# A count matrix built inside the message pass instead of behind it

## The chip, the cores and the metric

The kernel runs on one core of a Trainium2 chip. The metric is the time of one execution on the device in microseconds. The engines are TensorE (PE, with PEld for its weight loads), VectorE (DVE), ScalarE (ACT), GpSimd (POOL) and SyncE (SP, here only for transfers); each runs its own list of instructions in order, and they wait for each other by semaphores.

## The reference

Two graph layers over 12,500 nodes and 412,500 edges, sorted by their destination `dst`.

```python
# layer 0, a message network
msg_in = concat([x[src], edge_attr], -1)          # 128 + 32 features
h = gelu(layernorm(msg_in @ W1 + b1, g1, be1))    # 256 wide
agg = segment_sum(h @ W2 + b2, dst)
u = gelu(layernorm(concat([x, agg], -1) @ Wu + bu, gu, beu))
x = layernorm(x + (u + x))
# layer 1, two graph convolutions
deg = segment_sum(1, concat(dst, all nodes));  dinv = 1 / sqrt(deg)
for W, b, g, be in two layers:
    h = relu(batchnorm(segment_sum((h @ W)[src] * dinv[src] * dinv[dst], dst) + b, g, be))
x = layernorm(x + (h + x))
```

The convolutions need, for each pair (source, destination), how often that edge occurs. It depends on `src` and `dst` alone, is the same for both convolutions, and is what this case calls the count matrix.

## The kernel before

**Stages, in order.** `prepare` (folded weights, the lowest destination of each group), `node_table` (a table row of 320 numbers for each node), `message_pass` (the messages of layer 0, summed into `acc` in HBM), `edge_codes` (a code for each edge), `count_edges` (the count matrix), `node_update`, and then for each of the two convolutions `conv_table`, `conv_pass`, `leftover` and `batch_norm`; `last_norm` ends it. Between stages all engines meet.

**The message pass** goes in 404 steps over groups of 1,024 edges, which are 8 tiles of 128 edges, one edge to a partition. `ring_steps` writes four steps (k = 0 to 3) as one loop body; buffers have four slots (RING). The tiles of a step form four chunks of two tiles. A group s goes through the engines so:
- SyncE loads the source indices and the edge features of a group (L491 to L495), three groups ahead at most.
- GpSimd gathers 8 times 128 table rows into `msg_rows` (L510), as soon as the slot's old rows have been used (`scaled`).
- TensorE multiplies the edge features with `wm` into `msg_ps_e` (L526, `edge_part`). `ea_t` holds four tiles on its 128 partitions, 32 features each; `wm` has four copies that are zero but in one tile's 32 rows. `msg_ps_e` has two buffers, so chunk c waits until VectorE has joined chunk c - 2 (`joined`). An fp32 product is two instructions.
- VectorE adds them to the gathered rows (L569, `join`, one instruction for a chunk), computes the variance (L575 to L587), and for each pair of groups the inverse root by Newton steps (L593 to L617).
- Two steps later the rows of group s are scaled and shifted: chunks 0 and 1 by VectorE (L632), chunks 2 and 3 by ScalarE's `multiply` (L736) and then VectorE's `shift` (L642); ScalarE applies the gelu (L745).
- TensorE sums them by destination with a one-hot matrix of 64 columns (L538, `segment_sum`; the one-hot is VectorE's L623, `place`), chunks 0 and 1 three steps and chunks 2 and 3 four steps after the join. VectorE adds the sum to a window of 64 nodes (L439), which ScalarE loads from and stores to `acc` (L426, L433), one after the other, since windows overlap.

The order of the work on each engine is written by hand. TensorE's step is `edge_part` of chunks 0 and 1, `segment_sum` of chunks 2 and 3 of s - 4, `edge_part` of chunks 2 and 3, `segment_sum` of chunks 0 and 1 of s - 3. VectorE has an even step (k = 0, 2), which contains the Newton steps of a pair, and an odd one (k = 1, 3). In an even step ScalarE's order is store, multiply, load, gelu; in an odd one multiply, store, load, gelu.

`iota` and `be1`, constants of VectorE's instructions, are held in PSUM (`msg_ps_const`).

**The code of an edge** (`edge_codes`) is the block of 128 nodes of its source times 11, plus its destination's distance from the lowest one of its pair of tiles (0 to 10), or -1 where that does not fit. `row_of` is the source's place within the block. So the counts of a pair of tiles are a matrix of 128 rows (place) by 1,089 columns (99 blocks by 11).

**`count_edges`** goes over 2,112 tiles in 96 parts of 22. For each tile VectorE writes a one-hot of 128 columns from `row_of` (L872) and one of 1,089 columns from `code` (L874), both bf16 from an fp16 ramp, into four slots. TensorE multiplies them in three products of 363 columns, two tiles added up in PSUM (L888), two sets of banks. ScalarE writes each pair's 1,089 columns into `count_held` (L899). For each 22 tiles SyncE stores `count_held` to HBM (L910), two buffers in turn.

## Time and profile before

| | us |
|---|---|
| median of 3 runs | 9619.18 (9608.14 to 9620.71) |
| the profiled execution | 9592.34 |
| its span, first to last instruction | 9590.6 |
| messages: first to last join's start | 200.8 to 4243.3 |
| counting stretch | 4318.14 to 5618.7 (last store issued) |
| busy in the span: PE, DVE, ACT, POOL | 8143.0, 5702.8, 3012.0, 5279.7 |

In a timeline a row gives start, duration, engine, line and operation, what it writes and reads, and in brackets the idle time of the engine before it and what ended that. `x8` means eight like instructions merged into one row. On VectorE and ScalarE an instruction is listed for somewhat longer than it holds up the next one, so the distance between two starts is what an instruction costs its engine.

### The profile page before, as it was taken

How to read it: one execution, taken by the hardware profiler on the slowest of the kernel's cores; microseconds unless marked ns; L12 is line 12 of the kernel's file. 1: busy time of each engine (PE TensorE's matmuls, PEld its weight loads, DVE VectorE, ACT ScalarE, POOL GpSimd, SP SyncE). 2: the span in 40 equal slices, each digit the busy share in tenths (PEclk: the TensorE clock that was granted, in tenths of full speed). 3: DMA queues.
4: the chain of work that ended last, by engine and by line, in shares of the span. 5: the costliest groups of instructions: out<-in, count | busy, mean ns of one | idle time of the engine just before them, and what ended most of it. 6: DMA issues, size and time to landing. Idle time of an engine off the chain costs nothing. (4 is left out here: it accounts for less than half of the span.)

```text
span 9590.6 us, 175483 instructions
## 1 busy us (share of the span) xinstructions
PE 8143.0 (85%) x42333; PEld 4404.2 (46%) x42333; DVE 5702.8 (59%) x16860; ACT 3012.0 (31%) x4832; POOL 5279.7 (55%) x5564
## 2 busy tenths in 40 slices
PE   5888888888888888868888876999999489999982
PEld 3544445554554545534444453444444244444441
DVE  5888888888888888879999975111111221111114
ACT  2333333333333333329999953000000010000002
POOL 1777777777777777750000003766666256666650
PEclk8999999999999999989999998999999799999995
DMA  6666666666666666654555555877777477877783
GB/s 200 171 171 171 171 171 171 171 171 171 171 171 171 171 171 171 171 134 212 222 226 228 222 215 181 259 251 254 253 248 249 103 251 249 256 249 248 248 223 101
DMA packets 1010088, 1922.26 MB, mean 200 GB/s; under 512 B 242342, under 2 KB 843679, under 8 KB 996512
## 3 DMA queue, kind: packets, MB, share of 16 engines
q1 hardware_dynamic: 620614, 1075.64, 32.6%
q0 software_dynamic: 266496, 757.95, 29.2%
q10 hardware_dynamic: 122560, 83.43, 2.8%
q8 instruction: 222, 3.64, 0.2%
q14 instruction: 196, 1.61, 0.0%
HBM read 1535.57 MB, written 380.84 MB: 200 GB/s over the span
## 5 line engine op out<-in xcount | busy, mean ns | idle before, releaser
L987 POOL DMA_INDIRECT conv_rows<-conv_table,conv_idx x2304 | 2204.0, 957 | 2797.2 <-DMA conv_idx<-in_src 1753.8
L510 POOL DMA_INDIRECT msg_rows<-table,msg_idx x3232 | 3056.2, 946 | 987.9 <-issue 883.5
L1022 PE MATMUL conv_ps_dense<-conv_adj,split 128*128 128x484 bf16 x14112 | 3021.4, 373 | 143.1 <-DMA conv_adj<-counts 75.0
L526 PE MATMUL msg_ps_e<-wm,msg_ea_t 128*128 128x288 f32 x6464 | 1986.5, 448 | 574.2 <-DVE msg_rows L569 557.0
L1022 PEld LDWEIGHTS conv_ps_dense<-conv_adj,split 128*128 128x128 bf16 x14112 | 1350.3, 97 | 1687.5 <-issue 143.1
L526 PEld LDWEIGHTS msg_ps_e<-wm,msg_ea_t 128*128 128x128 f32 x6464 | 1198.3, 200 | 1298.9 <-DVE msg_rows L569 880.6
L538 PE MATMUL msg_ps_sum<-msg_hid,msg_onehot 128*64 128x257 f32 x6464 | 1609.6, 392 | 11.5 <-ACT msg_hid L745 11.5
L569 DVE TENSOR_TENSOR msg_rows<-msg_rows,msg_ps_e 128x576 f32<-128x576 f32 x1616 | 1213.7, 751 | 638.3 <-DMA msg_rows<-table,msg_idx 529.0
L1045 DVE TENSOR_TENSOR cols<-cols,conv_ps_dense 128x11 f32 x2112 | 353.4, 167 | 1931.9 <-DVE cols L1045 1300.2
L888 PE MATMUL count_ps<-count_marks,count_rows 128*128 128x363 bf16 x6336 | 1143.7, 320 | 204.5 <-ACT count_held L899 151.8
L899 ACT ACTIVATE count_held<-count_ps 128x1089 bf16<-128x1089 f32 x1056 | 1184.7, 1178 | 168.4 <-PE count_ps L888 164.7
L745 ACT ACTIVATE msg_hid<-msg_hid 128x512 f32<-128x512 f32 x1616 | 884.3, 618 | 971.3 <-DVE msg_hid L642 971.3
L538 PEld LDWEIGHTS msg_ps_sum<-msg_hid,msg_onehot 128*64 128x64 f32 x6464 | 832.0, 139 | 758.1 <-issue 337.8
L736 ACT ACTIVATE msg_hid<-msg_rows,msg_rstd 128x256 f32<-128x256 f32 x1616 | 685.8, 495 | 1527.5 <-DVE msg_rstd L617 1516.9
L1623 ACT ACTIVATE cols<-cols,colc 128x896 f32<-128x896 f32 x28 | 29.2, 1041 | 3503.5 <-DVE cols L1630 3503.5
L874 DVE TENSOR_SCALAR count_marks<-ramp,code 128x1089 bf16<-128x1089 f16 x2112 | 1059.9, 502 | 0.1
L888 PEld LDWEIGHTS count_ps<-count_marks,count_rows 128*128 128x128 bf16 x6336 | 534.8, 98 | 813.4 <-DVE count_marks L874 557.4
L632 DVE SCALAR_TENSOR_TENSOR msg_hid<-msg_rows,msg_rstd,msg_ps_const 128x256 f32<-128x256 f32 x1616 | 717.5, 476 | 7.1
L872 DVE TENSOR_SCALAR count_rows<-ramp,row_of 128x128 bf16<-128x128 f16 x2112 | 526.9, 249 | 35.0 <-PEq L144 2.7
L642 DVE TENSOR_TENSOR msg_hid<-msg_hid,msg_ps_const 128x512 f32<-128x512 f32 x808 | 533.4, 681 | 1.6 <-ACT msg_hid L736 1.3
L1045 DVE TENSOR_TENSOR cols<-cols,conv_ps_near 128x64 f32 x288 | 63.9, 222 | 745.5 <-PE conv_ps_near L1009 487.5
L623 DVE TENSOR_TENSOR msg_onehot<-msg_ps_const,place 128x512 f32<-128x512 f32 x404 | 274.1, 678 | 0.0
(212 smaller groups left out, 3277.0 us busy)
## 6 DMA issues: line engine op xcount, KB each, us to landing
conv_adj<-counts SPq DMA_DIRECT2D x1344, 423.5 KB
counts<-count_held SPq DMA_DIRECT2D x96, 2964.5 KB, 8.6
msg_ea_t<-in_ea_t SPq DMA_DIRECT2D x404, 128.0 KB
msg_ea_n<-in_ea_n SPq DMA_DIRECT2D x404, 128.0 KB
msg_rows<-table,msg_idx POOLq DMA_INDIRECT x3232, 3.3
conv_rows<-conv_table,conv_idx POOLq DMA_INDIRECT x2304
msg_window<-acc ACTq DMA_DIRECT2D x404, 64.2 KB
acc<-msg_window ACTq DMA_DIRECT2D x404, 64.2 KB
```

The costliest lines, as they stand in the source:

```text
L510: nc.gpsimd.indirect_dma_start(rows[:, k, t, :], None, m["table"], bass.IndirectOffsetOnAxis(idx[:, k * TG + t:k * TG + t + 1], axis=0)).t ...
L526: last = nc.tensor.matmul(ps_e[:, c % 2, j, 0:TV], ea_t[:, k, t // QK, :], m["wm"][:, t % QK, :], start=True, stop=True)
L538: ins = nc.tensor.matmul(ps_sum[k % 2][0:WIN, 0:HC], onehot[:, k, t, :], hid[:, k, t, :], start=(t == 0), stop=(t == TG - 1))
L569: nc.vector.tensor_tensor(r, r, ps_e[:, c % 2, :, 0:TV], ALU.add).then_inc(joined, 1)
L632: ins = nc.vector.scalar_tensor_tensor(out=hid[:, k, t, 0:H], in0=rows[:, k, t, 0:H], scalar=rstd[:, k % 2, t:t + 1], in1=be1, op0=ALU.mul ...
L736: ins = nc.scalar.activation(hid[:, k, t, 0:H], rows[:, k, t, 0:H], ACT.Identity, scale=rstd[:, k % 2, t:t + 1])
L745: nc.scalar.activation(h, h, ACT.Gelu).then_inc(activated, 1)
L874: nc.vector.tensor_scalar(marks[:, k, :], m["ramp"][:, :], code[:, bass.ds(n, 1)], None, ALU.is_equal).then_inc(marked, 1)
L888: last = nc.tensor.matmul(ps[:, bank, c, 0:MW], rows[:, k, :], marks[:, k, c * MW:(c + 1) * MW], start=(t % 2 == 0), stop=(t % 2 == 1))
L899: nc.scalar.activation(held[:, h, :, j * SLOTS:(j + 1) * SLOTS].rearrange("p (c b) s -> p c b s", c=3), ps[:, (h * SUB + j) % 2, :, 0:MW]. ...
L987: nc.gpsimd.indirect_dma_start(rows[:, r, t, :], None, m["conv_table"][layer], bass.IndirectOffsetOnAxis(idx[:, r * TG + t:r * TG + t + 1] ...
L1022: last = nc.tensor.matmul(ps_dense[k][:, 0:dense], m["split"][:, c * CH_B + b, q * D:(q + 1) * D], adj[:, n % A_RING, :, :, b * SW:(b + 1) ...
```

## The change

`count_edges` is gone as a stage. `edge_codes` runs before the message pass, and the counting is written into the message pass's steps. One loop of four steps takes 22 tiles, so 101 loops have 2,222; the 110 beyond the real ones have code -1 and count nothing.
- **VectorE:** at the end of an even step `mark_rows` writes the one-hots of the places, for 12 (k = 0) or 10 (k = 2) tiles in one instruction, with `ramp_row` in PSUM as one operand. At the end of each step `mark_codes` writes the one-hots of the codes, tile by tile as before, for 3, 3, 3 and 2 pairs of tiles (k = 0 to 3). Before each it waits until TensorE has counted what the slot held.
- **TensorE:** the pairs marked in one step are counted in the next one. A count group is one third (363 columns) of a pair: two products. The 9 groups (6 for the batch of two pairs) are spread over the step, 2, 2, 1, 2, 1 and 1 between the parts of `edge_part` and `segment_sum`. `ps_count` has two banks; group n waits until group n - 2 is evicted.
- **ScalarE:** evicts each third by itself (363 columns), 2 groups at the start of its step, 3 behind an odd step's multiply and ahead of the store, 4 behind the store and ahead of an even step's multiply.
- **SyncE:** one store of the counts in each loop, behind the edge loads of the fourth step. For the two buffers the loop body of SyncE and ScalarE is written for eight steps (`double_ring_steps`).
- To make room in SBUF and PSUM: `wm` is one copy, and `edge_part` multiplies 32 partitions of `ea_t` with the same 32 of `wm`; the window and its PSUM bank are shared by two groups, one on partitions 0 to 63 and one on 64 to 127; `place_first` is gone; `row_of` is fp16; the weights of `prepare` are freed earlier.

```diff
-def count_edges(nc, sh, m):          # the whole stage, L846 to L914
...
@@ message_pass @@
-        ps_sum = [ctx.enter_context(nc.psum_tensor(f"msg_ps_sum{k}", [P, 512], F32)) for k in range(2)]
+        ps_both = ctx.enter_context(nc.psum_tensor("msg_ps_sum", [P, 512], F32))
+        ps_sum = [ps_both[h * WIN:(h + 1) * WIN, 0:HC] for h in range(2)]
+        ps_count = ctx.enter_context(nc.psum_tensor("msg_ps_count", [P, 2, 512], F32))
+        row_marks = sb("msg_row_marks", [P, CT, P], BF16)
+        code_marks = sb("msg_code_marks", [P, MARKS, 2, MB * SLOTS], BF16)
+        counts = sb("msg_counts", [P, 2, MB, SW], BF16)
@@ SyncE @@
+            def keep_counts(done, h, at):
+                sp.wait_ge(evicted, done * (3 * SUB))
+                carry(sp, m["went"][2])
+                sp.dma_start(m["counts"][h][bass.ds(at, 1), :, :].rearrange("o p w -> p (o w)"),
+                             counts[:, h, 0:sh.NT, :].rearrange("p b w -> p (b w)")).then_inc(counts_out[h], 16)
+                if k == RING - 1 and not isinstance(s, int):
+                    keep_counts(i, 1 - h, at if h else at - 1)
@@ TensorE @@
-                        last = nc.tensor.matmul(ps_e[:, c % 2, j, 0:TV], ea_t[:, k, t // QK, :], m["wm"][:, t % QK, :],
+                        r = slice(t % QK * ED, (t % QK + 1) * ED)
+                        last = nc.tensor.matmul(ps_e[:, c % 2, j, 0:TV], ea_t[r, k, t // QK, :], m["wm"][r, :],
+            def count(i, k, first, last):
+                for n in range(PAIRS_OF[k][0] * 3 + first, min(PAIRS_OF[k][0] * 3 + last, PAIRS_OF[k][-1] * 3 + 3)):
+                    p, c = divmod(n, 3)
+                    if c == 0:
+                        pe.wait_ge(marked, i * CT + (2 * p + 2))
+                    if n == 0:
+                        wait_for(pe, evicted, i * (3 * SUB))
+                    elif n >= 2:
+                        pe.wait_ge(evicted, i * (3 * SUB) + (n - 1))
+                    for j in range(2):
+                        ins = nc.tensor.matmul(ps_count[:, n % 2, 0:MW], row_marks[:, 2 * p + j, :],
+                                               code_marks[:, p - PAIRS_OF[k][0], j, c * MW:(c + 1) * MW],
+                                               start=(j == 0), stop=(j == 1))
+                    ins.then_inc(counted, 1)
             def step(s, i, k):
                 edge_part(s, i, k, (0, 1))
+                count_part(0, 2)
                 if not isinstance(s, int):
-                    segment_sum(s - 4, k, (2, 3))
+                    segment_sum(s - 4, k, (2, ))
+                count_part(2, 4)
+                if not isinstance(s, int):
+                    segment_sum(s - 4, k, (3, ))
+                count_part(4, 5)
                 edge_part(s, i, k, (2, 3))
+                count_part(5, 7)
                 if not isinstance(s, int) or s >= 3:
-                    segment_sum(s - 3, (k - 3) % RING, (0, 1))
+                    segment_sum(s - 3, (k - 3) % RING, (0, ))
+                count_part(7, 8)
+                if not isinstance(s, int) or s >= 3:
+                    segment_sum(s - 3, (k - 3) % RING, (1, ))
+                count_part(8, 9)
@@ VectorE @@
+            def mark_rows(i, k):
+                first, last = ROW_BATCH[k]
+                if not (isinstance(i, int) and i == 0):
+                    dve.wait_ge(counted, i * (3 * SUB) - (3 * SUB - last // 2 * 3))
+                n = last - first
+                nc.vector.tensor_tensor(row_marks[:, first:last, :], ramp_row[:, None, :].broadcast_to([P, n, P]),
+                                        m["row_of"][:, bass.ds(i * CT + first, n)][:, :, None].broadcast_to([P, n, P]),
+                                        ALU.is_equal)
+            def mark_codes(i, k):
+                for n, p in enumerate(PAIRS_OF[k]):
+                    if k >= 1:
+                        dve.wait_ge(counted, i * (3 * SUB) + (3 * PAIRS_OF[k - 1][n] + 3))
+                    elif not (isinstance(i, int) and i == 0):
+                        before = PAIRS_OF[3][n] if n < 2 else PAIRS_OF[2][n]
+                        dve.wait_ge(counted, i * (3 * SUB) - (3 * SUB - 3 * before - 3))
+                    for j in range(2):
+                        nc.vector.tensor_scalar(code_marks[:, n, j, :], m["ramp"][:, :],
+                                                m["code"][:, bass.ds(i * CT + (2 * p + j), 1)], None,
+                                                ALU.is_equal).then_inc(marked, 1)
@@ even_step, at its end @@
                 for c in range(DVE_CH, NC_CH):
                     shift(s - 2, (k - 2) % RING, c)
+                mark_rows(i, k)
+                mark_codes(i, k)
@@ odd_step, at its end @@
                 var_eps(s, k)
+                mark_codes(i, k)
@@ ScalarE @@
+            def evict(i, k, h, at, first, last):
+                for n in range(PAIRS_OF[k][0] * 3 + first, min(PAIRS_OF[k][0] * 3 + last, PAIRS_OF[k][-1] * 3 + 3)):
+                    p, c = divmod(n, 3)
+                    if n == 0:
+                        act.wait_ge(counts_out[h], at * 16 + 16)
+                    act.wait_ge(counted, i * (3 * SUB) + (n + 1))
+                    nc.scalar.activation(
+                        counts[:, h, c * BANK_B:(c + 1) * BANK_B, p * SLOTS:(p + 1) * SLOTS],
+                        ps_count[:, n % 2, 0:MW].rearrange("p (b s) -> p b s", s=SLOTS), ACT.Copy).then_inc(evicted, 1)
+                evict_part(0, 2)
                 if k % 2 and (not isinstance(s, int) or s >= 2):
                     multiply(s - 2, (k - 2) % RING, pair)
+                evict_part(2, 5)
                 if not isinstance(s, int):
-                    store(act, s - 4)
+                    store(act, s - 4, k)
+                evict_part(5, 9)
                 if k % 2 == 0 and (not isinstance(s, int) or s >= 2):
                     multiply(s - 2, (k - 2) % RING, pair)
```

## Rows read from the trace of the kernel before

**Rows 1.** Busy time of stretches: us (count) per engine, granted clock, queues' share, GB/s.

```profile
480.00:3840.00 3360.00, 2900.81 (x10759) 1682.09 (x10759) 2759.98 (x7392) 1275.66 (x2688) 2541.39 (x2689) 0.96 0.62 171
4400.00:5500.00 1100.00, 966.62 (x5369) 452.52 (x5368) 1071.48 (x3580) 1001.42 (x896) 0.00 (x0) 1.00 0.53 224
...
6000.00:6240.00 240.00, 236.82 (x1571) 117.48 (x1570) 45.10 (x199) 0.00 (x0) 173.20 (x181) 0.99 0.81 259
```

**Rows 2.** Timeline of GpSimd, a message step: start, us, work, [idle before].

```profile
2009.56 0.94 POOL L510 DMA_INDIRECT msg_rows<-table,msg_idx  x1 [0.30 <-issue]
2010.80 0.95 POOL L510 DMA_INDIRECT msg_rows<-table,msg_idx  x1 [0.30 <-issue]
```

**Rows 3.** The page's costliest groups: busy, mean ns, idle before.

```profile
L510 POOL DMA_INDIRECT msg_rows<-table,msg_idx x3232 | 3056.2, 946 | 987.9 <-issue 883.5
...
L899 ACT ACTIVATE count_held<-count_ps 128x1089 bf16<-128x1089 f32 x1056 | 1184.7, 1178 | 168.4 <-PE count_ps L888 164.7
```

**Rows 4.** The join's line: min/median/max ns, first and last start.

```profile
L569 DVE TENSOR_TENSOR msg_rows<-msg_rows,msg_ps_e x1616: 737/753/756, 200.8 to 4243.3; 128x576 f32<-128x576 f32 x180
```

**Rows 5.** VectorE's waits, 480 to 3840 us: total, times, longest.

```profile
DVE msg_rows L569 <- DMA msg_rows<-table,msg_idx: 425.8, 458, 2.3
DVE msg_rows L569 <- PE msg_ps_e L526: 59.2, 91, 1.6
...
DVE msg_window L439 <- PE msg_ps_sum L538: 27.6, 67, 0.9
```

**Rows 6.** Timeline at the start and behind the end of the counting stretch.

```profile
4318.14 0.26 DVE L872 TENSOR_SCALAR count_rows<-ramp,row_of 128x128 bf16<-128x128 f16 x1 [2.71 <-PEq L144]
...
5628.29 0.40 SPq L1260 DMA_DIRECT2D upd_sums<-acc  x1
```

**Rows 7.** Issues of transfers, 4400 to 5500 us: count, size, us to landing.

```profile
counts<-count_held SPq DMA_DIRECT2D x82, 2964.5 KB, 8.6
```

**Rows 8.** Timelines of VectorE, TensorE and ScalarE in the counting stretch.

```profile
4800.33 0.50 DVE L874 TENSOR_SCALAR count_marks<-ramp,code 128x1089 bf16<-128x1089 f16 x1
4800.74 0.24 DVE L872 TENSOR_SCALAR count_rows<-ramp,row_of 128x128 bf16<-128x128 f16 x1
...
4801.25 2.17 PE L888 MATMUL count_ps<-count_marks,count_rows 128*128 128x363 bf16 x12 [0.30 <-ACT count_held L899]
...
4799.94 2.24 ACT L899 ACTIVATE count_held<-count_ps 128x1089 bf16<-128x1089 f32 x2 [0.23 <-PE count_ps L888]
```

**Rows 9.** Timeline of VectorE, even step's end and odd step.

```profile
2010.12 0.38 DVE L587 TENSOR_SCALAR msg_var<-msg_dot 128x8 f32<-128x8 f32 x1
...
2013.63 0.75 DVE L569 TENSOR_TENSOR msg_rows<-msg_rows,msg_ps_e 128x576 f32<-128x576 f32 x1
2014.29 0.47 DVE L632 SCALAR_TENSOR_TENSOR msg_hid<-msg_rows,msg_rstd,msg_ps_const 128x256 f32<-128x256 f32 x1
...
2015.74 0.41 DVE L439 TENSOR_TENSOR msg_window<-msg_window,msg_ps_sum 64x257 f32<-64x257 f32 x1
2016.07 0.68 DVE L623 TENSOR_TENSOR msg_onehot<-msg_ps_const,place 128x512 f32<-128x512 f32 x1
2016.67 0.47 DVE L632 SCALAR_TENSOR_TENSOR msg_hid<-msg_rows,msg_rstd,msg_ps_const 128x256 f32<-128x256 f32 x1
2017.06 0.74 DVE L569 TENSOR_TENSOR msg_rows<-msg_rows,msg_ps_e 128x576 f32<-128x576 f32 x1
```

**Rows 10.** Line L587: min/median/max ns, first and last start.

```profile
L587 DVE TENSOR_SCALAR msg_var<-msg_dot x404: 158/172/422, 209.5 to 4246.2; 128x8 f32<-128x8 f32 x135
```

**Rows 11.** Timeline of TensorE in a message step.

```profile
2001.76 1.95 PE L538 MATMUL msg_ps_sum<-msg_hid,msg_onehot 128*64 128x257 f32 x8
2003.65 2.21 PE L526 MATMUL msg_ps_e<-wm,msg_ea_t 128*128 128x288 f32 x8
2005.78 1.95 PE L538 MATMUL msg_ps_sum<-msg_hid,msg_onehot 128*64 128x257 f32 x8
```

**Rows 12.** Line L526: min/median/max ns, first and last start.

```profile
L526 PE MATMUL msg_ps_e<-wm,msg_ea_t x6464: 406/406/849, 194.8 to 4239.3; 128*128 128x288 f32 x196
```

201 lines of the change are left out of this document (84 added, 117 removed).

## The prediction

> **What bounds the kernel now.** I read four views in this order. First the busy time of stretches: there is a message stretch and after it a separate counting stretch [rows 1]. In 3,360 us of messages VectorE (82%) and TensorE (86%) are both busy nearly all the time and ScalarE for 38%, which says nothing yet about what ends a step. Second, GpSimd's own timeline: a gather starts every 1.25 us (2009.56, 2010.80), 0.94 us of it listed as work, and the next one comes after 0.30 us in which it waits for nothing but its own issue [rows 2]. There are 3,232 of them [rows 3]; 404 steps of 8 at 1.252 us are 404 x 10.014 = 4,046 us, and the first and last join stand 4,042 us apart [rows 4]. So the step is the gathers' issue, 10.01 us. Third, VectorE's waits: in 3,360 us (83.9 loops of four steps) it waited 425.8 us for gathered rows, 59.2 and 27.6 us for TensorE [rows 5]. That is 6.1 us in each 40.06 us; its own work is 34.0 us in four steps. Fourth, the counting stretch: from the first row mark at 4318.14 to the first transfer of the next stage at 5628.29, 1,310 us [rows 6], with VectorE 97%, ScalarE 91% and GpSimd 0% busy [rows 1].
>
> The trade is therefore clear: 1,310 us go, and VectorE, which has 6.1 us free per four steps, gets more than that to do.
>
> **What is removed.** The counting stretch with its end. What it ends with (a store landing 8.6 us after its issue [rows 7]) falls into the message stretch's own tail of segment sums and window adds behind the last join. The code computation moves ahead of the message stretch and costs what it did. I take 1,305 us. The copy of place falls away and wm's fill shrinks, once each, in front of the messages; I count nothing for them (0 to 5 us gained). The window now alternates between two halves of 64 partitions, with the same transfers, additions and waits in the same places of their queues: nothing.
>
> **What VectorE gets.** In four steps there are now 22 tiles (101 loops make 2,222, of which 2,112 are real). Each needs a code mark of 1,089 elements: 4800.33 to 4800.74 is 0.41 us between starts [rows 8], so 22 x 0.415 = 9.1 us. The row marks become two instructions of 12 and 10 times 128 elements, with one operand in PSUM. No row has this size; the nearest are the window add (257 elements, 2015.74 to 2016.07, 0.33 us) and the one-hot (512 elements, also PSUM, 2016.07 to 2016.67, 0.60 us) [rows 9]. Their slope is 1.06 ns an element with 0.06 us fixed, so 1.69 + 1.42 = 3.1 us. (At the counting stretch's price, 22 x 0.16 us, it would be 3.5.) Sum: 34.0 + 9.1 + 3.1 = 46.2 us in four steps, 11.55 a step, over the gathers' 10.01. GpSimd then has 6 us of slack in four steps and VectorE becomes the bound. This is the floor.
>
> **The port.** One row shows VectorE held up by a gather. The small L587 takes 0.172 us at the median but 0.422 at most [rows 10]. The instance at 2010.12 took 0.38 us and ended at 2010.50, the moment at which the gather from 2009.56 (0.94 us) ended [rows 9, 2]. It is an SBUF to SBUF tensor_scalar, the kind of the code marks; none of those has run beside gathers in this trace. So a gather takes something that this kind needs for about its last 0.25 us. Bounds: nothing, if the gathers give way, and 22 x 0.25 = 5.5 us. 9.1 us of marks meet about 6 or 7 gathers, each costing at most 0.25: I take 1.6 us. What GpSimd loses in turn (a wait of at most one mark, 0.4 us, some seven times, 3 us) fits into its 6 us. Sum: 47.8.
>
> The Trainium skill (SBUF — State Buffer, § Who interferes with whom) says more: VectorE in a two-port mode and GpSimd exclude each other for a whole instruction, whichever came first. By the whole 0.94 us of a gather each mark would wait up to four times longer; L587's longest wait of 0.25 us speaks against holding that long. It is a rival below.
>
> **What TensorE gets.** Eight edge products are listed with 2.21 us, one takes 0.406 [rows 11, 12]: a spacing of (2.21 - 0.406)/7 = 0.258 us. From 2003.65 the sums follow at 2005.78, so the change costs 2.13 - 7 x 0.258 = 0.32 us, 0.07 more than a spacing. With the same change the eight sums (2001.76 to 2003.65) have (1.89 - 0.32)/7 = 0.225 us, and I take 0.08 for any change [rows 11]. Counts: 12 in 2.17 us with the last one's end [rows 8], so below 0.18; I take 0.17 us. A step is now 16 x 0.258 + 16 x 0.225 + 16.5 x 0.17 + 12 changes x 0.08 = 11.5 us against VectorE's 11.95. That is little room, and the order within a step decides. Counts wait for marks that stand last in VectorE's step, and edge chunks 2 and 3 stand behind five of the nine count groups and two segment sums. From the first count to edge chunk 2: 10 counts 1.7, 8 sums 1.8, 4 edge products 1.0, five changes 0.4, hand-over about 0.2: 5.1 us. The first pair of marks is done 1.7 us before VectorE's step ends (four more marks), in the batch of two pairs only 0.8 us before. So chunk 2 is there 3.4 us into the next step, or 4.3. VectorE wants it after two joins (0.66 each, 2013.63 to 2014.29), the window add 0.33, the one-hot 0.60 and some small ones: at 2.7 us in an even step, and at 3.4 in an odd one with its three scales of 0.39 (2016.67 to 2017.06) [rows 9]. The odd steps just hold; the two even ones wait 0.7 and 1.6 us, less 0.1 for marks stretched by the port: 2.1 us. Bounds: 0, and 1.5 us in every step, 6. Here something is queued behind each wait: behind a late mark both the segment sums and the edge products of TensorE, and for these VectorE's joins.
>
> The products of 32 rows (ea_t and wm now cut to 32 partitions) I leave at 0.258: the same 288 columns are streamed. No row has such a form. The Trainium skill (TensorEngine Tiling (Array Packing), § Key Properties) says that tiles of 32 rows can work in parallel, and that a change of mode drains the engine. The trace agrees with the second by its 0.08 us. The first is a rival.
>
> **What ScalarE gets.** 33 evictions of 363 elements: two of 1,089 are listed with 2.24 us and one takes 1.18 [rows 8, 3], 1.06 us from start to start. A third of that is 0.35; with a fixed part I take 0.40 (the whole 1.06 would be the other end), 13 us in four steps beside 0.38 x 40.06 = 15 [rows 1]. It isn't the bound, but in an even step its multiply stands behind the last eviction, which waits for the ninth count group: 9.5 us after the first one, 7.6 into the step, so multiply starts near 8.2 and its first pair is ready at 9.0, where VectorE wants it at about 8.7. I take 0.5 us (0 to 2).
>
> **Transfers.** A count store of 2,964.5 KB leaves every four steps [rows 7]. In the counting stretch 82 of them in 1,100 us hold 0.53 of the queues, 7.1 us each; the messages hold 0.62 x 40.06 = 24.9 us [rows 1, 7]. Together 32 us in 50.8, a share of 0.63; 0.81 was reached elsewhere [rows 1]. So not the bound, but windows and gathers come later while a store runs: 0.4 us (0 to 2). SyncE issues one transfer more in four steps, behind the edge loads of the fourth; it waits for evictions that end in the loop's first step, which is about where SyncE then stands, as its loads run three steps ahead; the next loads are not due before a step later, so the wait costs nothing.
>
> **The sum.** 46.2 + 1.6 + 2.1 + 0.5 + 0.4 = 50.8 us in four steps, 101 times 5,131 us. Against the profiled execution of 9,592 us: - 4,046 - 1,305 + 5,131 = 9,372. The median of the runs shown is 27 us above that execution, so 9,400 us, 2.3% faster. Break-even is at 53.0 us in four steps; each microsecond there is 101 us of the time.
>
> **Rivals.**
> A. The covers hold: waits and port cost 1 to 2 us in four steps, 47.2 to 48.3, 9,035 to 9,150 us. For it: TensorE's 11.5 is below VectorE's step on average. Against: the early edge chunks are tied to the last marks.
> B. The loop of marks, counts and edge chunk 2 becomes the bound, slower than before. Its place is the even step's third join. The pieces above, with some 0.5 us more at each of TensorE's waits for an eviction and for marks, give 13.4 us a step or more, 53.5 to 55 in four, 9,670 to 9,820 us. It decides as soon as VectorE's waits for TensorE pass 5 us in four steps. For it: TensorE has only 0.4 us of room a step and is in order. Against: VectorE's rising time also gives TensorE more.
> C. The port is held for a whole gather: each of the seven gathers beside marks costs 0.9 us and not 0.25, 4.7 us more, 55.5, 9,870 us. Against it stands the 0.25.
> D. Edge products run in parallel, half their time: chunk 2 is 0.5 us earlier and TensorE 2 us a step lighter; waits fall by 1.5 to 2 us, 49.0, 9,220 us.
>
> **How the numbers follow.** Chances: forecast (49.5 to 52.7 us) 0.44, A 0.10, D 0.15, B 0.20, C 0.06, and 0.05 for within 0.2% of before, which is about what a measurement of this kernel can tell. Faster 0.69, same 0.05, slower 0.26. The range takes in D, the near half of A and more than half of B: 48.0 to 54.1 us, 9,120 to 9,730; the forecast's own is 9,270 to 9,590.
>
> **What would show it.** Right: gathers with waits for VectorE of about 5 to 6 us in four steps; code marks of mean duration above 0.50 us, some up to 0.75; VectorE waiting at the third join for TensorE in even steps, 1 to 2 us, hardly in odd ones; four steps 49.5 to 52.7 us; the stages after unchanged. Wrong, if VectorE has hardly a wait (A), if TensorE has none and VectorE's joins wait in every step (B), if marks take over 1 us (C), or if two edge products start nearer than 0.2 us (D).

## The result, and the profile after

The changed kernel takes 9,803.3 us (median of 4 runs, 9,799.7 to 9,805.1); beside it the kernel before took 9,619.9 us. The ratio is 1.0196, 95% interval 1.0184 to 1.0209: 2% slower, where 2.3% faster was forecast. The profiled execution spans 9,803.3 us.

The page's costliest groups of the changed kernel (columns: busy us, mean ns of one, idle time before them and what ended it):

```profile
L545 POOL DMA_INDIRECT msg_rows<-table,msg_idx x3232 | 3279.2, 1015 | 2216.7 <-DVE msg_hid L711 913.7
...
L590 PE MATMUL msg_ps_count<-msg_code_marks,msg_row_marks 128*128 128x363 bf16 x6666 | 1667.4, 365 | 1518.4 <-DVE msg_code_marks L736 1371.4
...
L638 DVE TENSOR_TENSOR msg_rows<-msg_rows,msg_ps_e 128x576 f32<-128x576 f32 x1616 | 1204.7, 746 | 40.8 <-PE msg_ps_e L562 25.7
...
L736 DVE TENSOR_SCALAR msg_code_marks<-ramp,code 128x1089 bf16<-128x1089 f16 x2222 | 968.9, 506 | 8.6
...
L562 PE MATMUL msg_ps_e<-wm,msg_ea_t 32*128 32x288 f32 x6464 | 627.3, 455 | 55.9 <-DMA msg_ea_n<-in_ea_n 47.0
L453 DVE TENSOR_TENSOR msg_window<-msg_window,msg_ps_sum 64x257 f32<-64x257 f32 x404 | 170.3, 421 | 853.5 <-PE msg_ps_sum L574 838.1
```

The last row is the result. The window add idled 853.5 us, 838.1 of it for TensorE's segment sums: 8.3 us in each of 101 loops of four steps. Before, VectorE waited for these sums 27.6 us in 83.9 loops [rows 5]. The joins, where the waits were forecast, idled 40.8 us in all. GpSimd now waits for VectorE, which was forecast, but 13.2 us in each loop (913.7 us for L711 and 422.5 us for L701 in 101 loops) and not 5 to 6.

The busy time of a stretch of the messages (the columns of [rows 1]):

```profile
480.00:5300.00 4820.00, 3493.14 (x17108) 1409.30 (x17106) 3998.58 (x9885) 2718.27 (x5740) 2865.64 (x2825) 0.87 0.59 181
```

VectorE is busy for 83% of it, hardly more than the 82% of before, ScalarE for 56%, and the granted TensorE clock has come down from 0.96 to 0.87. From here on "the loop" is the mean time of four steps between first joins in the message stretch: 40.0 us before, 54.6 us after. The two stages end (first transfer of the next one) at 5,792.0 us instead of 5,628.3 [rows 6]. I come back to the other 49 us.

TensorE's timeline in one odd step (start, duration, work, [idle before]):

```profile
2011.34 0.77 PE L562 MATMUL msg_ps_e<-wm,msg_ea_t 32*128 32x288 f32 x8
2016.77 1.39 PE L590 MATMUL msg_ps_count<-msg_code_marks,msg_row_marks 128*128 128x363 bf16 x4 [4.66 <-DVE msg_code_marks L736]
2018.09 1.98 PE L574 MATMUL msg_ps_sum<-msg_hid,msg_onehot 128*64 128x257 f32 x4
2020.00 1.40 PE L590 MATMUL msg_ps_count<-msg_code_marks,msg_row_marks 128*128 128x363 bf16 x4
2021.32 1.61 PE L574 MATMUL msg_ps_sum<-msg_hid,msg_onehot 128*64 128x257 f32 x4
2022.87 0.48 PE L590 MATMUL msg_ps_count<-msg_code_marks,msg_row_marks 128*128 128x363 bf16 x2
2023.28 0.77 PE L562 MATMUL msg_ps_e<-wm,msg_ea_t 32*128 32x288 f32 x8
```

and VectorE's beside it:

```profile
2018.21 0.74 DVE L638 TENSOR_TENSOR msg_rows<-msg_rows,msg_ps_e 128x576 f32<-128x576 f32 x1
...
2019.93 0.47 DVE L701 SCALAR_TENSOR_TENSOR msg_hid<-msg_rows,msg_rstd,msg_ps_const 128x256 f32<-128x256 f32 x1
2023.07 0.43 DVE L453 TENSOR_TENSOR msg_window<-msg_window,msg_ps_sum 64x257 f32<-64x257 f32 x1 [2.67 <-PE msg_ps_sum L574]
```

Read it so. TensorE has nothing to do from 2012.11 to 2016.77, as its next instruction is a count group whose marks come last in VectorE's step. Then four count groups and two segment sums follow; the second sum (chunk 3) ends at 2022.9, and only this releases the window add, which VectorE reached at 2020.40. It also shows a second thing: four count products take 1.39 us here and 0.79 elsewhere in the same trace, four sums 1.98 instead of 1.08. After the idle stretch TensorE works at the lower level of its clock (1.2 GHz): the granted clock is 1.00 from 2007 to 2012 and 0.54 from 2016.77 to 2022.87. From 2022.87 on, where two count products take 0.48 us again, it is 1.00, which is 2.4 GHz.

Lastly ScalarE's timeline where its loop body of eight steps begins anew, and one of the page's two instruction queues (packets, MB, share), after and then before:

```profile
2032.32 0.89 ACT L854 ACTIVATE msg_counts<-msg_ps_count 128x363 bf16<-128x363 f32 x2 [0.93 <-issue]
2035.25 0.89 ACT L854 ACTIVATE msg_counts<-msg_ps_count 128x363 bf16<-128x363 f32 x2 [2.04 <-issue]
...
q14 instruction: 462, 3.78, 0.1%
```

```profile
q14 instruction: 196, 1.61, 0.0%
```

ScalarE stands for 2.0 us without waiting for any engine, 266 more instruction packets are fetched in the whole run, and this one step in eight takes 16.5 us on the mean where its twin four steps away takes 14.8. The steps behind it win most of that back: a loop that begins so takes 54.9 us and the other one 54.4.

### The profile page after: what moved, and what is told of

Read it like the earlier page. It is cut to its first block and busy times, and to the rows that moved or that the text cites. A ratio compares the mean times of both kernels' runs of the same rounds, so it can differ in the third digit from the quotient of the medians.

```text
span 9803.3 us, 178473 instructions
## 1 busy us (share of the span) xinstructions
PE 7510.0 (77%) x42663; PEld 3458.9 (35%) x42663; DVE 5688.4 (58%) x15055; ACT 3402.2 (35%) x7109; POOL 5499.4 (56%) x5563
## 5 line engine op out<-in xcount | busy, mean ns | idle before, releaser
L545 POOL DMA_INDIRECT msg_rows<-table,msg_idx x3232 | 3279.2, 1015 | 2216.7 <-DVE msg_hid L711 913.7
L590 PE MATMUL msg_ps_count<-msg_code_marks,msg_row_marks 128*128 128x363 bf16 x6666 | 1667.4, 365 | 1518.4 <-DVE msg_code_marks L736 1371.4
L854 ACT ACTIVATE msg_counts<-msg_ps_count 128x363 bf16<-128x363 f32 x3333 | 1596.8, 504 | 1900.3 <-PE msg_ps_count L590 1774.7
L574 PE MATMUL msg_ps_sum<-msg_hid,msg_onehot 128*64 128x257 f32 x6464 | 1976.9, 437 | 14.4 <-ACT msg_hid L843 14.4
L590 PEld LDWEIGHTS msg_ps_count<-msg_code_marks,msg_row_marks 128*128 128x128 bf16 x6666 | 504.7, 106 | 2732.7 <-issue 1820.4
L638 DVE TENSOR_TENSOR msg_rows<-msg_rows,msg_ps_e 128x576 f32<-128x576 f32 x1616 | 1204.7, 746 | 40.8 <-PE msg_ps_e L562 25.7
L736 DVE TENSOR_SCALAR msg_code_marks<-ramp,code 128x1089 bf16<-128x1089 f16 x2222 | 968.9, 506 | 8.6
L701 DVE SCALAR_TENSOR_TENSOR msg_hid<-msg_rows,msg_rstd,msg_ps_const 128x256 f32<-128x256 f32 x1616 | 717.6, 476 | 7.1
L562 PE MATMUL msg_ps_e<-wm,msg_ea_t 32*128 32x288 f32 x6464 | 627.3, 455 | 55.9 <-DMA msg_ea_n<-in_ea_n 47.0
L453 DVE TENSOR_TENSOR msg_window<-msg_window,msg_ps_sum 64x257 f32<-64x257 f32 x404 | 170.3, 421 | 853.5 <-PE msg_ps_sum L574 838.1
L711 DVE TENSOR_TENSOR msg_hid<-msg_hid,msg_ps_const 128x512 f32<-128x512 f32 x808 | 539.7, 679 | 1.1 <-ACT msg_hid L834 0.4
L562 PEld LDWEIGHTS msg_ps_e<-wm,msg_ea_t 32*128 32x128 f32 x6464 | 255.7, 184 | 312.0 <-issue 260.3
L723 DVE TENSOR_TENSOR msg_row_marks<-msg_ps_const,row_of 128x1536 bf16<-128x1536 f32 x202 | 326.8, 1618 | 0.0
```

What stands on the lines that cost most here:

```text
L545: nc.gpsimd.indirect_dma_start(rows[:, k, t, :], None, m["table"], bass.IndirectOffsetOnAxis(idx[:, k * TG + t:k * TG + t + 1], axis=0)).t ...
L562: last = nc.tensor.matmul(ps_e[:, c % 2, j, 0:TV], ea_t[r, k, t // QK, :], m["wm"][r, :], start=True, stop=True)
L574: ins = nc.tensor.matmul(ps_sum[k % 2], onehot[:, k, t, :], hid[:, k, t, :], start=(t == 0), stop=(t == TG - 1))
L590: ins = nc.tensor.matmul(ps_count[:, n % 2, 0:MW], row_marks[:, 2 * p + j, :], code_marks[:, p - PAIRS_OF[k][0], j, c * MW:(c + 1) * MW], ...
L638: nc.vector.tensor_tensor(r, r, ps_e[:, c % 2, :, 0:TV], ALU.add).then_inc(joined, 1)
L701: ins = nc.vector.scalar_tensor_tensor(out=hid[:, k, t, 0:H], in0=rows[:, k, t, 0:H], scalar=rstd[:, k % 2, t:t + 1], in1=be1, op0=ALU.mul ...
```

## The experiments

All are edits of the changed kernel except e6. Times are ratios to the kernel before, run beside each on the same chip (9,589 to 9,607 us), with 95% intervals. The stage of the convolutions, which no edit touches, varied by up to 54 us from one profile to another (see Open), so I compare small differences by the loop. Where no stretch is named, VectorE's waits are those of 480 to 5000 us.

**e1, the sums first.** My first theory: only the place of the sums is wrong.

```diff
  edge_part(s, i, k, (0, 1))
+ segment_sum(s - 4, k, (2, 3))
- count_part(0, 2); segment_sum (2, ); count_part(2, 4); segment_sum (3, ); count_part(4, 5)
+ count_part(0, 5)
  edge_part(s, i, k, (2, 3))
```

> The changed kernel with one change of order on TensorE: both segment sums of s - 4 come directly behind the edge products of chunks 0 and 1, ahead of the first five count groups, as before the change. In the changed kernel a loop of four steps takes 54.6 us, 8.3 of them VectorE's waits at the window add. Theory (the window add waits because its segment sums stand behind counts that wait for the last marks): the waits at the window add go, a loop takes 46.5 to 48.5 us, total 9,000 to 9,190 us. Rival 1 (counts and evictions are themselves too slow, so the wait only moves to the third join): a loop stays above 53 us, total above 9,640. Rival 2 (the window add waits for ScalarE's window transfers, late behind evictions): the waits stay where they are, 9,750 to 9,850.

**e2, no idle stretch.** The products are computed again into the same place.

```diff
- for j in range(CHUNK):                                    # edge products of chunk c
+ for j in [*range(CHUNK)] * (5 if c < 2 and k % 2 else 1):
```

> The changed kernel, in which TensorE in odd steps repeats the edge products of chunks 0 and 1 five times (same operands, same result), so that it is at work while it would otherwise wait 4 to 6 us for the first marks. Theory (after that wait TensorE goes at its lower clock, which makes counts and sums in odd steps take 6.1 us where 3.7 would do): the window add's wait in odd steps falls from 2.5 to below 1 us, a loop of four steps from 54.6 to about 51, total about 9,430 us. Rival (the clock plays no part): not faster than 9,750, and slower than 9,803 if the repeats delay the first counts.

e1: 1.0149 (1.0132 to 1.0166), 9,733 us, loop 54.0. e2: 0.9896 (0.9876 to 0.9916), 9,495 us, loop 51.7. VectorE's waits of e1 (total, times, longest):

```profile
DVE msg_rows L634 <- PE msg_ps_e L562: 440.0, 344, 5.7
DVE msg_window L453 <- DMA msg_window<-acc: 199.2, 154, 3.0
```

The wait for the sums is gone and stands at the third join instead, since edge chunks 2 and 3 are still behind five count groups, and for a part at the window's load. So my theory falls in this form and rival 1 holds. One more thing is in the same trace: the loops that begin with the restart of ScalarE's body take 55.7 us, the others 52.6, where the changed kernel has 54.9 and 54.4. So in the loops without the restart the new order is worth 1.8 us, and in those with it, 0.8 us are lost.

In e2 the idle stretch is filled, and TensorE's timeline reads:

```profile
2020.64 4.27 PE L562 MATMUL msg_ps_e<-wm,msg_ea_t 32*128 32x288 f32 x40
2026.07 0.79 PE L590 MATMUL msg_ps_count<-msg_code_marks,msg_row_marks 128*128 128x363 bf16 x4 [1.16 <-DVE msg_code_marks L736]
2026.79 1.08 PE L574 MATMUL msg_ps_sum<-msg_hid,msg_onehot 128*64 128x257 f32 x4
2027.80 0.80 PE L590 MATMUL msg_ps_count<-msg_code_marks,msg_row_marks 128*128 128x363 bf16 x4
2028.53 1.08 PE L574 MATMUL msg_ps_sum<-msg_hid,msg_onehot 128*64 128x257 f32 x4
2029.54 0.48 PE L590 MATMUL msg_ps_count<-msg_code_marks,msg_row_marks 128*128 128x363 bf16 x2
```

and VectorE's wait at the window add:

```profile
DVE msg_window L453 <- PE msg_ps_sum L574: 455.7, 258, 3.2
```

From the first count to the last one ahead of edge chunk 2 it is 3.5 us here (2026.07 to 2029.54) at a granted clock of 1.00, and 6.1 us in the changed kernel (2016.77 to 2022.87) at 0.54. 32 useless products in each odd step, whose results nobody needs, make the kernel 3% faster. So the clock costs 2.9 us of the loop, in this order of the work. The theory holds by the loop and misses by half at the window add: there the wait is gone in one odd step, and 1.9 of 2.4 us are left in the other.

**e3 and e4, one half each.** e3 keeps VectorE's marks; the counts and their evictions are left out and zeros are stored. e4 leaves out the marks and counts constant tiles instead.

```diff
e3:  def count_part(first, last):       +    return      (evict_part likewise)
e4:  def mark_rows / mark_codes(i, k):  +    return
```

> The changed kernel without the count products and their evictions; VectorE's marks stay and wait for nothing, and zeros are stored as counts. Theory (VectorE's own work is 46.2 us in four steps, and the gathers cost it nothing): 46.3 to 47 us, total 8,960 to 9,040 us, mean code mark 0.50 to 0.51 us. Rival (the marks and GpSimd's gathers hold each other up): above 48 us, total above 9,140, marks longer than 0.53 us.

> The changed kernel without VectorE's marks: TensorE counts constant tiles and waits for no mark, ScalarE evicts as before. Theory (products and evictions fit into a step, only their tie to the marks costs): the gathers bound the loop again, 40 to 41 us in four steps, total 8,330 to 8,430 us, gathers every 1.25 us. Rival (66 products and 33 evictions with two banks are too slow by themselves): above 44 us, total above 8,730.

e3: 8,999.6 us, 0.938 (0.9361 to 0.9398), loop 46.9. The window add's row of e3 (480 to 4800 us, 92 loops):

```profile
L453 DVE TENSOR_TENSOR msg_window<-msg_window,msg_ps_sum 64x257 f32<-64x257 f32 x370 | 154.4, 417 | 120.2 <-DMA msg_window<-acc 117.3
```

1.3 us of the 46.9 are this wait for windows, so VectorE's own work is 45.6 us; the forecast floor of 46.2 was nearly right, and the theory holds. e4: 9,276 us, 0.9668 (0.9648 to 0.9687), loop 49.7. Here the rival holds: e4, in which VectorE has 12 us less to do and nobody waits for a mark, is far from the gathers' 40. Its waits:

```profile
PEld msg_ps_count L590 <- ACT msg_counts L857: 1987.9, 2248, 4.5
...
DVE msg_window L453 <- PE msg_ps_sum L576: 1041.2, 286, 7.1
```

TensorE waits up to 4.5 us for an eviction. There are two count banks, so the third group needs the first one's eviction; ScalarE takes these in order, behind its gelu (2.2 us) and its multiply (1.7 us). That is a third cause beside place and clock.

The two traces also bear on the port, the access to SBUF that the prediction let VectorE and GpSimd compete for. GpSimd's gathers of 480 to 4800 us, with marks beside them (e3) and without (e4):

```profile
L546 POOL DMA_INDIRECT msg_rows<-table,msg_idx x2954 | 3000.2, 1016 | 1319.9 <-issue 817.2 <-DVE msg_hid L712 414.9 <-DVE msg_hid L702 87.8
```

```profile
L547 POOL DMA_INDIRECT msg_rows<-table,msg_idx x2784 | 2639.9, 948 | 1681.1 <-DVE msg_hid L712 891.5 <-issue 750.6 <-DVE msg_hid L702 39.0
```

**e5, the counts behind everything that VectorE waits for early.**

```diff
  edge_part(s, i, k, (0, 1))
+ segment_sum(s - 4, k, (2, 3))
+ edge_part(s, i, k, (2, 3))
+ count_part(0, 7)               (in place of the pieces between them)
```

> One edit to the changed kernel, in TensorE's step: edge chunks 0 and 1, both remaining segment sums, edge chunks 2 and 3, and only then the first seven count groups. Nothing that VectorE waits for in its first half then stands behind a wait for the marks. Theory (the 8.3 us of waiting per loop come from the place of the first five count groups in TensorE's order): the window add (L453) and the third join find their operands ready, VectorE's loop of four steps is its own work, 46.3 to 47 as in the run with marks alone, plus up to 1 us for windows that arrive late: 46.5 to 48.5, total 9,803 - 101 x (54.6 - 47.5) = about 9,090, range 8,990 to 9,190. Rival 1 (ScalarE's chain of evictions, multiply, window transfers and gelu is itself longer than VectorE's 46 us a loop, whatever the order of TensorE): loop 50 to 53, 9,340 to 9,640, with VectorE waiting for the window load (DMA) or for activated chunks rather than for edge chunks. Rival 2 (the counts, begun later, run into the next step's edge chunks 0 and 1, and the first join waits instead): L4 50 to 52, the wait stands at chunk 0.

1.0633 (1.0612 to 1.0654), 10,201 us, loop 58.4: the slowest of all.

```profile
DVE msg_rows L633 <- PE msg_ps_e L562: 327.6, 77, 5.1
DVE msg_window L453 <- DMA msg_window<-acc: 314.5, 230, 3.4
DVE msg_hid L706 <- ACT msg_hid L829: 162.6, 116, 2.6
```

In one odd step the counts begin at 2028.66, 3.1 us after the first join, where they began 1.4 us ahead of it (2016.77 and 2018.21). Each eviction comes later with them, and the last groups now stand in front of the next step's edge chunks 0 and 1: the first join of each loop waits 4.3 us. Rivals 1 and 2 both came in kind (waits for the window load and for activated chunks, and at the first join), and the loop of 58.4 us lies above the ranges of both.

**e6, the packed products alone**, in the kernel before.

```diff
- matmul(ps_e[...], ea_t[:, k, t // QK, :], m["wm"][:, t % QK, :])
+ r = slice(t % QK * ED, (t % QK + 1) * ED)
+ matmul(ps_e[...], ea_t[r, k, t // QK, :], m["wm"][r, t % QK, :])
```

> The kernel before with one edit: the edge products contract over the 32 rows that hold their edge features instead of all 128 (the rest are zero weights), so four of them may run side by side; nothing of the counts moves. Theory (GpSimd's gathers bound the step of before, so faster edge products free only TensorE): the same time within 0.3%, 9,570 to 9,620 where before takes 9,593; eight products in about 0.8 us instead of 2.2. Rival (the joins of before wait for TensorE often enough to pay): 1% faster, below 9,500. Rival 2 (TensorE, less busy, is granted half clock in that stage and the edge products become late): slower by 1% or more, and the granted clock of the message pass well under 0.95.

1.0004 (0.9994 to 1.0013). TensorE's busy time of 480 to 3840 us falls from 2,901 us [rows 1] to:

```profile
480.00:3840.00 3360.00, 2670.16 (x10750) 1248.16 (x10750) 2753.65 (x7390) 1275.53 (x2688) 2541.47 (x2688) 0.80 0.63 171
```

Its granted clock falls as well, from 0.96 to 0.80, and the time doesn't move: with the gathers as the bound neither matters. The theory holds.

**e7 to e13, other orders.** In e7 TensorE does edge chunks 0 and 1, both sums, three count groups, edge chunks 2 and 3, then the rest; ScalarE does its multiply ahead of the evictions in odd steps, and the window load ahead of the multiply in even ones. e9 has ScalarE's part alone, e8 is e7 with e2's repeats. In e10 the window load stands behind the sixth eviction; e11 adds repeats to that. e12 has e10's orders in odd steps only, e13 adds e2's repeats.

```diff
 TensorE (e7, e8, e10, e11; odd steps of e12, e13)
+ edge (0, 1); sums (2, 3); count_part(0, 3); edge (2, 3); count_part(3, 6);
+ sum (0, ); count_part(6, 8); sum (1, ); count_part(8, 9)
 ScalarE (e7 to e9)
+ odd: multiply;  evict_part(0, 5); store; evict_part(5, 9); load;  even: multiply;  gelu
 ScalarE (e10, e11; odd steps of e12, e13)
+ odd: multiply;  evict_part(0, 3); store; evict_part(3, 6); load; evict_part(6, 9);  even: multiply;  gelu
```

> The changed kernel with two orders altered and no work added. TensorE: edge chunks 0, 1; both late segment sums; count groups 0 to 2, which need at most one eviction; edge chunks 2, 3; then the other six groups around the early segment sums. ScalarE: in odd steps the multiply ahead of the evictions instead of behind two of them, in even steps the window load ahead of the multiply. Theory (what VectorE waits for stood behind groups that wait for marks and for evictions, and the evictions stood behind ScalarE's multiply): the loop of four steps falls to 48 to 50 us, total 9,803 - 101 x (54.6 - 49) = about 9,240, range 9,130 to 9,380. Rival (the order buys little because TensorE works the counts at the lower clock level after each idle stretch, as in the run with the sums first): loop 51.5 to 54, total 9,490 to 9,740, with half-clock rows behind the waits for marks.

> The kernel with both orders altered, and in odd steps TensorE repeats the edge products of chunks 0 and 1 five times, so that it is busy up to the last marks; results unchanged. If the granted clock still costs time once the orders are right, this is faster than the kernel with the orders alone by 0.5 to 2% (9,090 to 9,250); if the orders have taken all of it off VectorE's path, the two are within 0.3%, and the 3.5 us of added products in each odd step, now ahead of the late segment sums and the window add, may make it slower.

> The changed kernel with ScalarE's order alone altered (odd steps: multiply ahead of the evictions; even steps: window load ahead of the multiply). Theory (in odd steps the third group's eviction waits 1.7 us behind the multiply, and TensorE's chunk 3 sum behind it): the window-add wait of the odd steps falls from 2.4 and 2.6 us to about 1 each, loop 51.5 to 52.5, 9,490 to 9,600. Rival (the late marks and the half clock set those waits, not the multiply): loop 54 to 55, 9,740 to 9,840.

> The kernel with both orders altered, with two of ScalarE's placings changed again: the window load stands between the sixth and the seventh eviction in every step, so in even steps the multiply follows the evictions directly. Theory (in the run with both orders the odd steps took 10.1 to 11.0 us, and all that was lost came back in the even steps, where VectorE waited 2.2 to 2.3 us for the multiply (behind the load) and 1.1 to 1.6 us for the window load): these waits go, even steps 14.0 to 14.8 us, loop of four 49 to 51, total 9,803 - 101 x (54.6 - 50) = about 9,340, range 9,240 to 9,440. Rival (the multiply is late because ScalarE's nine evictions end too late in even steps, wherever the load stands): VectorE's wait before its shift (the added be1) stays over 1.5 us, loop 54 or more, 9,740 or more.

> The same kernel with TensorE repeating the edge products of chunks 0 and 1 (five times in odd steps, four in even ones) ahead of the late sums and the wait for the marks. Theory (half clock after an idle stretch still delays the first counts and edge chunks 2 and 3 in both kinds of step): faster than the same orders without it by 1 to 2.5%, 9,150 to 9,300. Rival (with the orders right nothing of it is on VectorE's path): within 0.3%. Whichever: if it is below 9,495 (the earlier run with repeated products alone), the orders and the clock add up.

> The changed kernel with the new orders in odd steps alone (TensorE: edge chunks 0, 1, both late segment sums, count groups 0 to 2, edge chunks 2, 3, the rest; ScalarE: multiply ahead of the evictions, window load after the sixth); even steps stay as in the changed kernel, where the evictions are done when the multiply's operand is. Theory (each kind of step lost its own time: odd ones 2.4 to 2.6 us each at the window add, even ones lose more by the new order, at the shift, than they win): odd steps 10.5 to 11.3, even ones as in the changed kernel (14.2, and 14.8 to 16.5), loop 50.5 to 52, total 9,803 - 101 x (54.6 - 51.3) = about 9,470, range 9,390 to 9,550. Rival (the steps are coupled: an odd step ended earlier only lets the next even one wait longer, as in the run with both orders): loop 53 or more, 9,640 or more.

> The same, with the edge products of chunks 0 and 1 repeated five times in odd steps, so that the wait for the marks in odd steps is worked through at the full clock. Theory: with the new odd order the sums and the window add come before the wait, so the half clock delays only edge chunks 2 and 3 there; the repeats take 3.5 us ahead of the sums. 9,350 to 9,470, up to 1.5% under the run without repeats. Rival (the clock no longer matters once the window add stands ahead of the counts): equal within 0.3%, or slower where the repeats delay the sums.

| run | ratio (95%) | us | loop |
|---|---|---|---|
| e7 | 1.0351 (1.0334 to 1.0368) | 9,945 | 56.1 |
| e8, with repeats | 1.0215 (1.0198 to 1.0232) | 9,814 | 54.8 |
| e9, ScalarE alone | 1.0380 (1.0362 to 1.0397) | 9,967 | 56.4 |
| e10 | 1.0058 (1.0042 to 1.0075) | 9,657 | 53.3 |
| e11, with repeats | 1.0234 (1.0211 to 1.0258) | 9,838 | 55.5 |
| e12 | 1.0036 (1.0021 to 1.0050) | 9,640 | 53.0 |
| e13, with repeats | 1.0006 (0.9997 to 1.0016) | 9,616 | 52.8 |

Most expectations were missed: of the theories none gave the time, while e12's rival (coupled steps) did, and e13's (repeats worth 0.3% at most). One pattern runs through it. In e7 the odd steps fall from 12.4 to 10.6 us and the even ones rise from 14.9 to 17.5. Where VectorE waits in e7, e10 and e12 (480 to 5000 us):

```profile
DVE msg_hid L707 <- ACT msg_hid L830: 344.1, 161, 3.4
DVE msg_window L453 <- DMA msg_window<-acc: 216.6, 159, 2.3
DVE msg_rows L634 <- PE msg_ps_e L562: 159.9, 216, 2.1
```

```profile
DVE msg_rows L634 <- PE msg_ps_e L562: 257.4, 242, 2.2
DVE msg_hid L707 <- ACT msg_hid L830: 205.3, 166, 3.0
```

```profile
DVE msg_window L453 <- PE msg_ps_sum L574: 462.6, 170, 5.2
```

Each order takes one of these waits away and gets another: the multiply of the even steps (L707), the window load, the third join, again the window add. In e12 the even steps wait 3.2 and 2.2 us at the window add, more than in the changed kernel (2.4 and 1.0), though nothing in their own orders was altered. So the steps are coupled, and something carries the delay from an odd step into the next. The repeats in odd steps gain 1.3% on e7 and 0.3% on e12; in e11, which has them in even steps too, they lose 1.7%, and the first join and the window add wait for TensorE.

**e14 and e15, ScalarE's blocks taken apart.** What carries the delay over should be the gelu block at a step's end, ahead of the next step's first evictions. It is put off by one step and goes, chunk by chunk, between the evictions.

```diff
 ScalarE, even step
+ evict 0-1, gelu(s-3, chunk 0), evict 2-4, store, gelu 1, evict 5-6, gelu 2, evict 7, gelu 3, evict 8, multiply, load
 ScalarE, odd step
+ evict 0, multiply chunk 2, evict 1, multiply 3, evict 2-3, gelu 0, evict 4, store, gelu 1, evict 5-6, gelu 2, evict 7, gelu 3, load, evict 8
```

> The changed kernel with ScalarE's order alone altered, work unchanged: the gelu of a tile group is put off by one step and issued chunk by chunk between the evictions, where ScalarE waits 0.9 us each time for TensorE's next group, instead of as one block of 2.2 us at the end of the step; in odd steps the multiply is split around the second eviction. TensorE's order is that of the changed kernel. Theory (TensorE and ScalarE form one coupled chain: with two count banks every block on ScalarE, 2.2 us of gelu and 1.7 us of multiply, stands in front of an eviction that TensorE's next group and with it the chunk 3 sum and the window add wait for): the window-add waits fall from 8.3 to 4 us per loop or less, loop 49.5 to 51, total 9,290 to 9,440. Rival (the late marks and the half clock after them are the chain, ScalarE only follows): loop 53.5 to 55, 9,690 to 9,840.

> The same with the edge products of chunks 0 and 1 repeated five times in odd steps. Repeats alone took 2.9 us off the loop. Theory (clock and ScalarE's blocks are separate losses and add): 2 to 3 us per loop under the run without repeats, 9,100 to 9,250. Rival (they are the same waits and only one of them counts): within 0.5% of the faster of the two single changes, 9,450 to 9,500.

e14: 1.0011 (1.0001 to 1.0021), 9,599 us, loop 52.7. e15: **0.9715 (0.9699 to 0.9731), 9,316 us**, loop 50.0. The page's row of the window add in e14 and in e15, which answers to the 853.5 us above:

```profile
L453 DVE TENSOR_TENSOR msg_window<-msg_window,msg_ps_sum 64x257 f32<-64x257 f32 x404 | 170.4, 422 | 681.4 <-PE msg_ps_sum L574 664.6
```

```profile
L453 DVE TENSOR_TENSOR msg_window<-msg_window,msg_ps_sum 64x257 f32<-64x257 f32 x404 | 170.4, 422 | 405.0 <-PE msg_ps_sum L574 381.7
```

Both are slower than their theory had them (e14 was to have half of the waiting left, e15 to end below 9,250), but the directions hold: e14 takes 1.9 us off the loop, though VectorE's order and TensorE's are untouched, and the losses nearly add: blocks 1.9, clock 2.9, both 4.6. e14 makes three edits at once (the gelu put off and split, the multiply split, the window's load moved), and no run takes them one by one. Most of what it gains is gained in the even steps (their waits fall from 2.4 and 1.0 us to 1.6 and 0.5); in the odd ones, where the multiply stands ahead of the third eviction, 2.1 and 2.4 us of 2.4 and 2.6 are left. So it is more the gelu's block than the multiply's, which is a reading and not shown by a run.

**e16 and e17, the sums first once more**, on top of e14; e17 with the products three times in odd steps.

```diff
+ e14's ScalarE with e1's TensorE order;  e17: [*range(CHUNK)] * (3 if c < 2 and k % 2 else 1)
```

> The kernel with the gelu spread between the evictions, and TensorE's order as in the run with the sums first: both late segment sums ahead of the count groups. There the sums-first order took only 0.6 us off the loop, because the evictions behind ScalarE's blocks then held the third join. Theory (with those blocks gone, edge chunks 2 and 3 follow the first five groups within 3.5 us of the last marks, and the third join wants them 3.5 to 4.5 us after them): the window-add waits go and the third join hardly waits, loop 47.5 to 50, total 9,090 to 9,340. Rival (after the idle stretch the first groups and the edge chunks run at half clock and the third join waits 1 to 2.5 us in each step): loop 51 to 53, 9,440 to 9,640.

> The same with the edge products of chunks 0 and 1 repeated three times in odd steps, ahead of the late sums. Theory (clock, place of the sums and ScalarE's blocks are three separate losses): loop 47 to 48.5, total 9,030 to 9,190, and below the 9,316 of the spread gelu with five repeats. Rival (what the sums' place brings is the same wait that the repeats had taken): within 0.5% of 9,316.

e16: 0.9858 (0.9841 to 0.9874), 9,448 us, loop 51.2. e17: 0.9798 (0.9782 to 0.9814), 9,395 us, loop 51.2. VectorE's waits of e16 and e17:

```profile
DVE msg_rows L634 <- PE msg_ps_e L562: 423.3, 350, 2.6
DVE msg_window L453 <- DMA msg_window<-acc: 6.6, 15, 1.2
```

```profile
DVE msg_rows L634 <- PE msg_ps_e L562: 395.9, 363, 3.4
```

With the blocks gone the sums' place is worth 1.5 us (52.7 to 51.2), where it had been worth 0.6. The difference lies in the loops with ScalarE's restart: in the others the sums first are worth 1.8 us in e1 (54.4 to 52.6) and 1.0 in e16 (52.1 to 51.1). The rest waits at the third join, most of it in even steps: 2.0 and 1.9 us in e16. Both ended above their theory's range. e16 lies in its rival's, but not for the rival's reason alone: in e17 the granted clock of 480 to 3840 us rises from 0.83 to 0.88, and the loop stays at 51.2. The total is 0.6% less, and of the 45 us between the two profiled executions 37 lie in the convolutions. So the repeats are worth nothing that shows with this order, and e17 misses both of its outcomes. e15 remains the fastest. It beats both kernels; against the changed one it is 0.953 of its time (0.950 to 0.956, quotient of the two ratios).

## Why the prediction was wrong, point by point

**The sign.** Its break-even was 53.0 us in four steps, forecast 50.8, measured 54.6. The difference of 3.8 us times 101 is 384 us; 9,400 + 384 = 9,784 of the 9,803.

| term, us in four steps | forecast | measured |
|---|---|---|
| VectorE's own work | 46.2 | 45.9 (54.6 less 8.5 at the window add and 0.2 at the joins); 45.6 in e3 |
| marks held by the port | 1.6 | about 0.2, contained in the 45.9 (mean mark 506 ns, median 499) |
| waits for TensorE | 2.1, third join, even steps | 8.3, window add, all four steps, and 0.2 at the joins |
| ScalarE's multiply | 0.5 | 0 (1.1 us idle in all at L711) |
| transfers | 0.4 | 0.2 (853.5 less 838.1 us at the window add, in 101 loops) |

**The step that failed** is "What TensorE gets", in three places. First, which instruction waits: it counted the window add as 0.33 us of work ahead of the third join, put its own wait at nothing without a reason, and asked only when edge chunk 2 is wanted. But the window add needs the chunk 3 sum of four steps ago, which stands behind four count groups, and it is wanted at about 2 us into the step, earlier than chunk 2. "The odd steps just hold" was therefore wrong most of all: they wait 2.4 and 2.6 us. Second, TensorE's prices came from a trace at 0.96 granted; nothing was charged for what an idle stretch before the counts does to them. e2 puts that at 2.9 us. Third, the evictions were priced by their sum (13 us in four steps) and by what they delay on ScalarE (the multiply), and not by what TensorE, with two count banks, waits for them. e14 puts the gelu and multiply blocks in front of them at 1.9 us together. What of the 8.3 us is left with both gone is 405.0 us in 101 loops, 4.0; no run takes that apart further.

**Rival B** had the chain of the result, marks, counts and what stands behind them on TensorE, and its size (53.5 to 55 us, 9,670 to 9,820), with the place wrong by one instruction: it had the third join, where nearly nothing waits. Its condition, waits for TensorE past 5 us, was met. That the size fits so well is in part luck, since B knew nothing of the clock's 2.9 us and made up its sum from a guessed 0.5 us at each wait. It was held against B that VectorE's rising time gives TensorE more. It gives it at the wrong moment: idle ahead of the last marks, where it costs the clock.

**Rival A's** cost of 1 to 2 us appears only in e3, where the counts are missing. **Rival C** fell: the longest of 2,222 marks took 0.68 us. **The port** was seen rightly and counted too often: 94 marks took 0.64 to 0.68 us instead of 0.50, each with a gather's end 0.27 us before its own, while six or seven in every loop, some 650, had been charged. **Rival D**: its condition was met. Eight products are listed with 0.77 us [rows 11 has 2.21], so they start about 0.05 us apart at most, and L562 is busy 627 us in all. By the Trainium skill (TensorEngine Tiling (Array Packing), § Key Properties) separate tiles can run their matmuls in parallel, and this trace agrees. In the kernel before it bought nothing (e6). In the changed kernel no run takes it back; that it bought nothing there either, since a faster TensorE only waits longer for the last marks, is argued and not shown.

**The counting stretch** went as forecast: outside the joins' stretch the two stages lost 1,296 us, where 1,305 had been taken. The code computation moved ahead (first join at 236.9 us instead of 200.8).

**Open.** The convolution stage took 3,513 us in the changed kernel's profiled execution and 3,470 before, with the same work in it. Over the profiles of all runs it spans 3,459 (e17) to 3,513; e3, e4 and e6 are at 3,466 to 3,472, e2, e12 and e15 at 3,497 to 3,505. No edit explains that, and I leave it unexplained. The restart of ScalarE's loop body is open too. The loop of four steps that it begins is longer than its twin by 0.5 us in the changed kernel, 3.1 in e1, 1.7 to 2.4 in e2, e4, e7, e10, e12 and e13, 1.3 in e14, 0.5 in e15 and 0.2 in e16. In e3, where ScalarE has no evictions and 214 instruction packets are fetched instead of 462, it is 0.1. That fits a refill of the long body; against it stands e11, which has the long body and 0.1 too. No run had a shorter body at the same work, so it isn't shown, and it stands unseparated inside the differences between the orders above.

## What to carry to other kernels

When work is moved so that one engine waits for another's last instruction, list everything queued behind that wait and take the one whose consumer comes first; moving only that one shifts the wait to the next in the list. An idle stretch on TensorE can be paid again behind it, at the lower clock, so its prices must not be taken from a trace in which it was busy. It is paid only where somebody waits for what comes next: five repeats gained 3% in e2 and e15, three gained nothing that shows in e17, and in e11, with repeats in every step, they cost 1.7%. With two buffers between producer and evictor, a block of other work on the evictor can be a stall on the producer: look whether it can be broken into pieces that fit the gaps.
